# Adaptive-norm block with attention and experts: values' rows turned once a batch, maxima of two heads by one instruction, exponentials of one head from three banks

## The chip, the cores and the metric

The kernel runs on one core of one Trainium2 chip. The metric is device time in microseconds for one execution, the median of several runs. The engines of a core work side by side and meet by semaphores: TensorE (PE) for matrix products, VectorE (DVE), ScalarE (ACT), GpSimd (POOL), and SyncE (SP), which here issues most DMAs. TensorE writes its results to PSUM, eight banks of 128 x 512 numbers of 32 bits.

## The reference

Eight batches of 512 tokens with 128 features. Attention has 16 heads of queries, but one head of keys and values (8 wide). Each token then goes to two of eight experts. Six modulation rows per batch come from a small product.

```python
mod = (silu(c) @ wmod)                       # sa, ca, ga, sb, cb, gb of each batch; |ga|, |gb| at least 0.25
h = layernorm(x) * (1 + ca) + sa
x = x + ga * attn(h, Wq, Wk, Wv)             # 16 heads of 8, one key/value head, softmax over 512 keys
h = layernorm(x) * (1 + cb) + sb
logits = h @ router_w.T                      # 8 experts, best two, softmax over the two
x = x + gb * sum_over_two(weight * (gelu(h @ w1.T + b1) @ w2.T + b2))
```

## The kernel before, in words

A first part (to about 77 us) normalizes the rows, projects them, and stores queries, keys and values as sums of three bf16 parts in memory. The part that the change touches begins at L777. It has two stages, with one instruction stream per engine, and their order is written out by hand.

Attention runs over 32 groups `g`: a batch `b = g // 4` and four heads (`G = 4`). A group has four steps `s` (128 keys each, or 128 queries for the maxima), and a step has four heads `j`. Softmax needs the maximum of each query, so the scores are made twice. `maximum(g + 2, s, j)` (L859) makes the scores of one head with queries on partitions, two groups ahead; `take_maximum` (L1131) reduces them on VectorE. At the start of a group `turn_maxima(g + 1)` (L871) transposes the maxima, VectorE copies them out (`take_turned`, L1136), POOL splits them into three bf16 parts (`split`, L1273), and SP writes these as extra rows into the query operand `Q` (`shift`, L780). Then `scores(g, s, u)` (L877) makes the scores with keys on partitions, already lessened by the maxima, for a pair of heads into banks 0 and 1 or 2 and 3; ScalarE takes the exponentials of the pair (1024 columns, L1040); `values(g, s)` (L891) multiplies them with the values and a column of ones, adding up in bank 7. When a group is done, ScalarE copies bank 7 out (`out_of_bank`, L1029, tile `att_u`), TensorE transposes it in the next group (`back`, L901, four transposes), and VectorE divides by the sums (`normalize`, L1142).

Banks 4, 5 and 6 are a ring (`RING = 3`), used in the one order that `ring_order` (L568) writes: a maximum of one head each, the turned maxima, the turned sums, and for the routing of earlier batches the turned rows, logits and ranks. A unit waits until the unit three before it has been taken out (`wait_free`, L610).

The work of a finished batch is spread over the groups that follow (`batch_at`): adding the attention to `x` and new variances on POOL, the normalized rows on ScalarE, the turned rows and logits on TensorE, the best two on VectorE (`top_two`, 13 small operations that follow one another), ranks on TensorE, slots on POOL, and `route` (L727): indirect DMAs by POOL that write each token twice into `h_sorted`, by expert. The operands of batch `b + 1` are loaded by SP in the first group of batch `b` (`load_operands`, three blocks, with `shift` after the first).

The second stage runs over 78 tiles of 128 sorted rows, 55 for batches 0 to 5 and 23 for the last two. `number_tiles` (L735) works out on VectorE which expert each tile has; SP fills the ends of the experts' rows (`fill`, L787, eight DMAs) and loads the tiles. TensorE turns a tile (`turn_rows`), multiplies it up (`up`, L950) and down (`down`, L959); ScalarE does the gelu; VectorE copies the expert's weights, the turned tile and the target rows (`to_now`), and adds the bias (`results`, L1181) into one of `YD = 4` buffers `ys`; POOL scatters it (`scatter`, L1282). `results(t)` waits for the scatter that last used its buffer. The last batch's own work (its attention sums, variances, rows, top two, ranks, slots, routes) stands between the first 23 tiles. From tile 61 on the results of whole batches are read back, mixed (`mix`, L1195), added to `x` and stored.

## Time and profile before

| | |
|---|---|
| time, median of 3 runs | 764.7 us (763.53 to 764.84) |
| the profiled execution: time | 765.58 us |
| the profiled execution: span from first to last instruction | 763.8 us |
| busy in the span: PE, DVE, ACT, POOL | 615.2, 544.3, 444.6, 319.7 us |
| mean granted clock of TensorE | 0.947 |

Matmuls overlap, so a busy TensorE is not always one at its peak: a matmul of 128x512 is listed with some 0.38 us, but four of them, one per 32 rows, run at once. The time between the starts of neighbouring entries says more than the length of one.

### The profile page before, as it was taken

To read this page: it belongs to the slowest core of one execution; us is meant where nothing else is said; L and a number is where in the kernel's file an instruction comes from. 1 tells how busy PE (TensorE), PEld (TensorE's weight loads), DVE (VectorE), ACT (ScalarE), POOL (GpSimd) and SP (SyncE) were. 2 spreads that over 40 slices of the span, in tenths; PEclk is the share of its full clock that TensorE was granted. 3 is DMA by queue.
4 is the path that set the end of the run, shared out by engine and by line. 5 is a ranking of instruction groups with operands and counts; after the bars stand their busy time and mean duration, and the time that the engine had idled before them with its cause. 6 is when DMAs were issued, how large, how long until landed. Compare 5 with 4: busy or idle time off the path is not lost.

```text
span 763.8 us, 19470 instructions
## 1 busy us (share of the span) xinstructions
PE 615.2 (81%) x6890; PEld 337.7 (44%) x6890; DVE 544.3 (71%) x1273; ACT 444.6 (58%) x747; POOL 319.7 (42%) x523
## 2 busy tenths in 40 slices
PE   1283979999988988898898898898666868999970
PEld 1142223433333333333333333322556868998870
DVE  4992787998887987887887887866242645555872
ACT  1173256778667667667677677678242445655651
POOL 3554001042165165075165164163064364655671
PEclk9997799999999999999999999999695989999995
DMA  8434030020010010110110110001211122225524
GB/s 237 163 104 154 21 131 2 3 77 2 24 69 17 28 64 16 36 56 16 42 52 16 49 43 17 3 15 37 54 53 45 44 67 61 71 76 149 155 78 126
DMA packets 44342, 47.29 MB, mean 62 GB/s; under 512 B 9768, under 2 KB 39704, under 8 KB 43512
## 3 DMA queue, kind: packets, MB, share of 16 engines
q1 hardware_dynamic: 35544, 34.57, 14.7%
q0 software_dynamic: 4544, 9.38, 3.7%
q10 hardware_dynamic: 4160, 2.10, 1.1%
q8 instruction: 57, 0.93, 0.5%
q14 instruction: 37, 0.30, 0.1%
HBM read 30.30 MB, written 17.47 MB: 63 GB/s over the span
## 4 chain that ended last, share of the span: by engine, by line
PE 61%; DVE 9%; issue 9%; ACT 4%; DMA 3%; POOL 2%; SPq 1%; another core or an unknown queue 1%; POOLq 0%; DVEq 0%; ACTq 0%
PE ps L867 15%; PE ps L897 11%; PE ps L887 10%; PE ps L966 9%; PE ps L955 9%; DVE neg_max L1133 5%; PE ps L906 2%; DMA Q<-max_parts 1%; ACT P L1040 1%; PE ps L946 1%; PE ps L914 1%; PE ps L929 1%; ACT parts L1072 1%; DVE ln_stats L1158 1%
## 5 line engine op out<-in xcount | busy, mean ns | idle before, releaser
L1133 DVE TENSOR_REDUCE neg_max<-ps 128x1 f32<-128x512 f32 x512 | 328.2, 685 | 56.2 <-PE ps L867 48.7
L1040 ACT ACTIVATE P<-ps,zero 128x1024 f32<-128x1024 f32 x256 | 277.5, 1114 | 125.8 <-PE ps L887 121.6
L867 PE MATMUL ps<-K,Q 128*32 128x512 bf16 x2048 | 189.9, 388 | 28.9 <-DVE neg_max L1133 13.8
L887 PE MATMUL ps<-Q,K 128*32 128x512 bf16 x2048 | 155.3, 381 | 7.7 <-DMA Q<-max_parts 4.9
L1072 ACT ACTIVATE parts<-ps,parts 128x128 f32<-128x128 f32 x312 | 89.1, 371 | 95.0 <-PE ps L955 68.1
L897 PE MATMUL ps<-P,V 128*32 128x512 f32 x1024 | 132.9, 596 | 0.9 <-ACT P L1040 0.9
L1286 POOL DMA_INDIRECT y_rows<-parts,to_now x78 | 82.5, 1058 | 104.1 <-DVE to_now L1178 85.3
L867 PEld LDWEIGHTS ps<-K,Q 128*32 128x32 bf16 x2048 | 53.1, 95 | 145.3 <-DVE neg_max L1133 81.2
L955 PE MATMUL ps<-parts 128*128 128x128 f32 x624 | 89.3, 289 | 13.4 <-issue 13.3
L966 PE MATMUL ps<-W,parts 128*128 x624 | 88.2, 287 | 8.9 <-ACT parts L1072 8.7
L70 POOL CAST max_parts<-neg_max_T 16x128 bf16<-16x128 f32 x32 | 9.0, 281 | 193.4 <-DVE neg_max_T L1140 191.9
L955 PEld LDWEIGHTS ps<-parts 128*128 128x128 f32 x624 | 81.7, 204 | 16.3 <-issue 16.1
L966 PEld LDWEIGHTS ps<-W,parts 128*128 128x128 f32 x624 | 80.5, 201 | 10.5 <-issue 10.4
L887 PEld LDWEIGHTS ps<-Q,K 128*32 128x32 bf16 x2048 | 50.8, 96 | 70.1 <-issue 20.7
L732 POOL DMA_INDIRECT h_sorted<-diag,slot x64 | 64.6, 1010 | 28.6 <-issue 12.2
L1186 DVE TENSOR_TENSOR parts<-ps,parts 128x128 f32<-128x128 f32 x78 | 22.5, 289 | 53.7 <-PE ps L966 35.8
L1167 DVE COPY parts<-W 128x644 f32 x78 | 40.0, 513 | 24.3 <-PE ps L955 9.5
L897 PEld LDWEIGHTS ps<-P,V 128*32 128x32 f32 x1024 | 31.5, 110 | 20.7 <-ACT P L1040 2.8
L1174 DVE COPY parts<-ps 128x128 f32<-128x128 f32 x78 | 22.0, 282 | 12.5 <-PE ps L946 11.6
L946 PE MATMUL ps<-consts,xs 128*128 128x128 f32 x78 | 22.6, 290 | 8.5 <-DMA xs<-h_sorted 7.8
L906 PE MATMUL ps<-consts,att_u 128*128 128x128 f32 x128 | 21.2, 289 | 7.5 <-ACT rk L1065 7.5
L401 POOL TENSOR_TENSOR parts<-rest,parts 128x512 bf16<-128x512 f32 (+1 forms) x16 | 18.5, 1173 | 20.5 <-ACT parts L386 20.5
(163 smaller groups left out, 534.8 us busy)
## 6 DMA issues: line engine op xcount, KB each, us to landing
Q<-q_parts SPq DMA_DIRECT2D x24, 384.0 KB
xs<-h_sorted SPq DMA_DIRECT2D x78, 65.0 KB
W<-w_t SPq DMA_DIRECT2D x2, 2048.0 KB, 11.0
Q<-y_rows SPq DMA_DIRECT2D x8, 512.0 KB
q_parts<-parts SPq DMA_DIRECT2D x8, 384.0 KB
X<-x ACTq DMA_DIRECT2D x4, 512.0 KB, 8.3
out<-Q SPq DMA_DIRECT2D x8, 256.0 KB, 4.0
Q<-max_parts SPq DMA_DIRECT2D x96, 4.0 KB
```

The source lines that it names most:

```text
L732: eng.indirect_dma_start(h_sorted[chunk_of(b)], bass.IndirectOffsetOnAxis(ap=slot[p][:, k, t:t + 1], axis=0), hs[p][:, t, :], None).then_i ...
L867: ins = eng.matmul(ring_bank(*unit)[QUAD * q:QUAD * (q + 1), :], Q[buffer_of(g)][:, g % NG * G + j, at:at + QUAD], K[buffer_of(g)][:, 0, : ...
L887: ins = eng.matmul(bank(2 * u + j)[QUAD * q:QUAD * (q + 1), :], K[p][:, 1, at:at + QUAD], Q[p][:, g % NG * G + 2 * u + j, :], start=True, ...
L897: ins = eng.matmul(bank(7)[QUAD * j:QUAD * (j + 1), :], V[buffer_of(g)][:, s, :], P[s % 2][:, j, :], start=(s == 0), stop=(s == T - 1), ti ...
L906: ins = eng.transpose(ring_bank("sums turned", g)[:, 128 * t:128 * (t + 1)], att_u[g % 2][:, 128 * t:128 * (t + 1)], ident)
L955: ins = eng.matmul(bank(t % UD)[:, TS * c:TS * (c + 1)], w1_now[t % HD][:, 128 * c:128 * (c + 1)], xsT[t % HD], start=True, stop=True)
L966: ins = eng.matmul(bank(DOWN_BANK[t % 2])[:, 0:D], hid[t % HD][:, c, :], W2[:, bass.ds(e, 1), c, :].rearrange("p a d -> p (a d)"), start=( ...
L1040: nc.scalar.activation(P[s % 2][:, 2 * u:2 * u + 2, :], bank(2 * u, 2).rearrange("p (j t) -> p j t", j=2), ACT.Exp, bias=zero[:], scale=SC ...
L1072: nc.scalar.activation(hid[t % HD][:, c, :], bank(t % UD)[:, TS * c:TS * (c + 1)], ACT.Gelu, bias=w1_now[t % HD][:, F + c:F + c + 1]).then ...
L1133: eng.tensor_reduce(neg_max[g % 2][:, j * T + s:j * T + s + 1], ring_bank("maximum", g, s, j), AX.X, ALU.max, negate=True).then_inc(ring_u ...
L1167: eng.tensor_copy(w1_now[t % HD], W1[:, bass.ds(e, 1), :].rearrange("p a d -> p (a d)")).then_inc(w_copied, 1)
L1286: eng.indirect_dma_start(y_rows, bass.IndirectOffsetOnAxis(ap=to_now[t % XD][:], axis=0), ys[t % YD], None).then_inc(scattered[t % YD], 16)
```

## The change

In the attention stage:

- One unit of the ring is now a pair of banks, the ring has two of them (banks 3 and 4, 5 and 6), and a maximum is made for two heads into both banks and reduced by one VectorE instruction of 128x1024.
- Scores and exponentials go head by head through banks 0, 1 and 2 (`SCORES = 3`): 512 exponentials of 512 columns instead of 256 of 1024.
- `back` and `normalize` per group are gone. SP moves the four heads' value rows and sums of each group by five DMAs into `heads_T` and `sums_T` (`regroup`). Once a batch TensorE turns the sums (`turn_sums`, four transposes of 16 rows) and the heads (`turn_heads`, four of 128 rows); VectorE takes reciprocals, ScalarE copies the heads, and `add_attention` does the division as a third operation.
- The turned maxima are copied out by ScalarE. Copies of the routing's units stand on ScalarE ahead of a step's exponentials, and their matmuls on TensorE ahead of the values.

In the tiles: eight buffers `ys` instead of four; `number_tiles(0)` before group 30's work instead of after it, with `fill(0)` ahead of the last regroupings; the last batches' work at other tiles (list below); `mix` and the last batches' sums by 128 tokens instead of by batch.

Tiles after which the last batches' work stands, before and after. TensorE: value turn of the last group ahead of tile 0, `turn_sums` 3 and `turn_heads` 5 after; ranks of batch 6 at 0, then 1; `turn_batch` 8, then 15; `logits` 10, then 18; ranks of batch 7 at 14, then 24. VectorE: `add_attention` 1, then 7; slots of batch 6 at 2, then 3; `stats` 2, then 8; `rows` 8, then 12; `top_two` 12, then 21; slots of batch 7 at 16, then 27; `number_tiles(1)` 18, then 30; `weigh` 22, then 33. POOL: variance and root 2, then 9; routes of batch 6 at 3 to 6, then 4 to 7; routes of batch 7 at 17 to 20, then 28 to 31.

```diff
-        RING = 3
+        RING = 2
+        SCORES = 3
+        REGROUPS = (G + 1) * 16
-        XD, YD, HD, UD = 8, 4, 4, 3
+        XD, YD, HD, UD = 8, 8, 4, 3
...
+                        if s == 2 and j == 1 and batch_at(g, 0) is not None:
+                            units.append(("sums turned", batch_at(g, 0)))
+                        if s == 2 and j == 3 and batch_at(g, 0) is not None:
+                            units.append(("heads turned", batch_at(g, 0)))
...
+            wait_taken(eng, "heads turned", b)
+            wait_taken(eng, "sums turned", b)
+            by_head = att[b % 2][:].rearrange("p t (h d) -> p t h d", h=NH)
+            own.link(eng.tensor_tensor(by_head, by_head, recip[b % 2][:, :, :, None].to_broadcast([128, T, NH, DK]), ALU.mult))
             own.link(eng.tensor_tensor(gated[:], att[b % 2][:], ga, ALU.mult))
...
+                def regroup(g):
+                    b, m = g // NG, g % NG
+                    eng.wait_ge(att_out, START + g + 1)
+                    if m == 0 and b >= 2:
+                        wait_full(eng, "heads turned", b - 2)
+                    for j in range(G):
+                        at = (m * G + j) * DK
+                        eng.dma_start(heads_T[b % 2][at:at + DK, :], att_u[g % 2][QUAD * j:QUAD * j + DK, :]).then_inc(regrouped[g % 2], 16)
+                    eng.dma_start(sums_T[b % 2][m * G:(m + 1) * G, :], att_u[g % 2][DK:128:QUAD, :]).then_inc(regrouped[g % 2], 16)
...
                 load_operands(eng, 1, 1, batch_loaded, 0, 3)
+                eng.wait_ge(row_out, START + B)
...
                         load_operands(eng, b, b % 2, batch_loaded, 0, 1)
+                    if g > 0 and g + 1 < GROUPS:
+                        regroup(g - 1)
                     if g + 1 < GROUPS:
                         shift(g + 1)
...
+                fill(0)
+                regroup(GROUPS - 2)
                 for t in range(NTILES):
                     load_tile(t)
+                    if t == 1:
+                        regroup(GROUPS - 1)
...
+                def scores(g, s, j):
+                    p, n = buffer_of(g), (g * T + s) * G + j
+                    if s == 0 and j == 0:
+                        eng.wait_ge(shift_loaded[g % 2], START + (g // 2 + 1) * 48)
+                    if n >= SCORES:
+                        eng.wait_ge(exp_done, START + n - SCORES + 1)
...
+                def turn_sums(b):
+                    for p in (0, 1):
+                        eng.wait_ge(regrouped[p], START + (b + 1) * (NG // 2) * REGROUPS)
+                    wait_free(eng, "sums turned", b)
+                    for t in range(T):
+                        ins = eng.transpose(ring_bank("sums turned", b)[:, NH * t:NH * (t + 1)],
+                                            sums_T[b % 2][:, 128 * t:128 * (t + 1)], ident[0:NH, 0:NH])
...
-                            if g + 2 < GROUPS:
+                            if j % 2 == 0 and g + 2 < GROUPS:
                                 maximum(g + 2, s, j)
                             if j % 2 == 0:
-                                scores(g, s, j // 2)
+                                scores(g, s, j)
+                                scores(g, s, j + 1)
+                            if s == 2 and j == 1 and batch_at(g, 0) is not None:
+                                turn_sums(batch_at(g, 0))
+                            if s == 2 and j == 3 and batch_at(g, 0) is not None:
+                                turn_heads(batch_at(g, 0))
...
                             if s > 0 and j == G - 1:
                                 values(g, s - 1)
...
+                            if s == 3 and u == 0 and batch_at(g, 0) is not None:
+                                heads_out(batch_at(g, 0))
+                            if s == 0 and u == 0 and batch_at(g, 3) is not None:
+                                turned(batch_at(g, 3))
+                            if s == 2 and u == 0 and batch_at(g, 3) is not None:
+                                logits_out(batch_at(g, 3))
+                            if s == 2 and u == 0 and batch_at(g, 4) is not None:
+                                ranks_out(batch_at(g, 4))
+                            exponentials(g, s, 2 * u)
+                            exponentials(g, s, 2 * u + 1)
                             if s == 0 and u == 0 and g > 0:
                                 out_of_bank(g - 1)
+                            if s == 0 and u == 0 and g + 1 < GROUPS:
+                                maxima_out(g + 1)
...
-                    eng.tensor_reduce(neg_max[g % 2][:, j * T + s:j * T + s + 1], ring_bank("maximum", g, s, j), AX.X, ALU.max,
+                    eng.tensor_reduce(neg_max[g % 2][:].rearrange("p (j t) -> p j t", j=G)[:, j:j + 2, s],
+                                      pair_banks("maximum", g, s, j).rearrange("p (n k) -> p n k", n=2), AX.X, ALU.max,
...
+                    if g == GROUPS - 2:
+                        number_tiles(eng, 0)
                     for s in range(T):
...
-                            if s == 0 and j == 3 and batch_at(g, 1) is not None:
+                            if s == 1 and j == 3 and batch_at(g, 1) is not None:
                                 stats(batch_at(g, 1))
...
+                        eng.wait_ge(first_done, START + b * T + t + 1)
...
+                    for t in range(T):
+                        eng.wait_ge(mix_own, START + b * MIX_OPS + t + 1)
+                        eng.tensor_tensor(res[p][:, t, :], res[p][:, t, :], mod_row[:, b, GB, :], ALU.mult).then_inc(mix_own, 1)
```

## Rows read from the trace of the kernel before

**Rows 1.** By stage: length; busy and count of PE, PEld, DVE, ACT, POOL; clock; DMA.

```profile
119.20:153.80 34.60, 34.60 (x496) 13.86 (x495) 32.18 (x57) 27.32 (x28) 4.21 (x12) 1.00 0.01 3
204.30:484.50 280.20, 252.46 (x3381) 97.20 (x3380) 231.99 (x466) 193.58 (x216) 125.11 (x265) 1.00 0.11 37
533.60:540.60 7.00, 0.01 (x1) 0.04 (x1) 0.74 (x2) 1.84 (x2) 0.00 (x0) 0.65 0.14 38
540.60:743.00 202.40, 169.77 (x1350) 164.04 (x1350) 114.77 (x400) 100.84 (x347) 108.34 (x112) 0.91 0.28 79
```

**Rows 2.** Groups by line, 120 to 520 us: busy us, mean ns; idle before, releasers.

```profile
L1133 DVE TENSOR_REDUCE neg_max<-ps 128x1 f32<-128x512 f32 x462 | 297.2, 685 | 37.2 <-PE ps L867 29.9 <-PE ps L906 1.9 <-PE ps L921 0.6
L1040 ACT ACTIVATE P<-ps,zero 128x1024 f32<-128x1024 f32 x238 | 258.3, 1113 | 115.7 <-PE ps L887 111.5 <-PE ps L897 3.9
...
L1033 ACT COPY att_u<-ps 128x512 f32<-128x512 f32 x29 | 16.9, 584 | 0.0
...
L929 PE MATMUL ps<-rw,diag 128*128 128x8 f32 x48 | 6.2, 255 | 0.2
```

**Rows 3.** Timeline of a plain group: start, length, engine, line, tiles, count.

```profile
131.31 4.92 DVE L1133 TENSOR_REDUCE neg_max<-ps 128x1 f32<-128x512 f32 x8
...
135.41 0.66 PE L906 MATMUL ps<-consts,att_u 128*128 128x128 f32 x4
135.99 0.40 PE L867 MATMUL ps<-K,Q 128*32 128x512 bf16 x4
```

**Rows 4.** Timeline of the first group of a batch (group 12).

```profile
316.14 0.76 SPq L163 DMA_DIRECT2D Q<-q_parts  x1
...
317.44 0.35 SPq L169 DMA_DIRECT2D V<-v_cols  x1
...
319.49 1.80 SPq L785 DMA_DIRECT2D Q<-max_parts  x3
...
324.35 0.63 PE L906 MATMUL ps<-consts,att_u 128*128 128x128 f32 x4 [1.26 <-ACT rk L1065]
```

**Rows 5.** DMA issues by line: count, KB each, us from issue to landing.

```profile
cT<-c_t SPq DMA_DIRECT2D x1, 4.0 KB, 1.7
```

**Rows 6.** Timeline: the shift of group 1, and the scores that wait for it.

```profile
104.75 1.82 SPq L785 DMA_DIRECT2D Q<-max_parts  x3
...
115.96 1.04 PE L887 MATMUL ps<-Q,K 128*32 128x512 bf16 x8 [4.89 <-DMA Q<-max_parts]
```

**Rows 7.** Timeline of the end: POOL adds a batch's rows.

```profile
752.74 1.26 POOL L1293 TENSOR_TENSOR Q<-Q,X 128x512 f32<-128x512 f32 x1 [7.38 <-DVE Q L1205]
```

**Rows 8.** Timeline of the seam: numbering begins, fills, first load of tiles.

```profile
517.83 0.21 DVE L744 TENSOR_TENSOR upto<-consts 128x64 f32<-128x64 f32 x1
...
526.64 9.64 SPq L792 DMA_DIRECT2D h_sorted<-fill_rows  x8
...
538.58 5.96 SPq L806 DMA_DIRECT2D xs<-h_sorted  x6
```

**Rows 9.** Stretches of the tiles, L1186 alone (a result each): DVE, clock, DMA.

```profile
540.50:551.50 11.00, 0.29 (x1) 0.60 0.25 61
...
564.00:595.00 31.00, 1.57 (x6) 0.67 0.16 48
...
611.00:624.00 13.00, 0.57 (x2) 0.74 0.22 62
...
645.00:700.00 55.00, 8.10 (x28) 1.00 0.27 76
```

**Rows 10.** Waits of VectorE in the tiles: us in total, times, longest.

```profile
DVE parts L1186 <- remote: 14.2, 4, 5.3
```

**Rows 11.** Timeline of POOL among the tiles.

```profile
557.68 0.20 POOL L636 TENSOR_TENSOR newton<-ln_stats 128x4 f32<-128x4 f32 x1 [0.96 <-DVE ln_stats L1158]
...
562.80 0.20 POOL L655 TENSOR_TENSOR shift<-less_mean,rstd 128x4 f32<-128x4 f32 x1
...
571.65 0.96 POOL L1286 DMA_INDIRECT y_rows<-parts,to_now  x1 [0.30 <-issue]
```

More of the change, by code:

```diff
@@ L516, in adaln_block @@
         xsT = [carved(parts[p], in_parts, 1156, TS) for p in range(HD)]
-        ys = [carved(parts[p], in_parts, 1284, D) for p in range(YD)]
+        ys = [sb(f"ys{p}", [128, D]) for p in range(YD)]
         CD = 4
@@ L537, in adaln_block @@
         shift_loaded = [sem(f"shift_loaded{p}") for p in (0, 1)]
+        regrouped = [sem(f"regrouped{p}") for p in (0, 1)]
         routed = [sem(f"routed{p}") for p in (0, 1)]
@@ L568, in ring_order @@
         def ring_order():
-            units = [("maximum", 0, n // G, n % G) for n in range(G * T)] + [("maxima turned", 0)]
-            units += [("maximum", 1, n // G, n % G) for n in range(G * T)]
+            units = [("maximum", 0, n // G, n % G) for n in range(0, G * T, 2)] + [("maxima turned", 0)]
+            units += [("maximum", 1, n // G, n % G) for n in range(0, G * T, 2)]
             for g in range(GROUPS):
@@ L578, in ring_order @@
                             units.append(("maxima turned", g + 1))
-                        if s == 2 and j == 1 and g > 0:
-                            units.append(("sums turned", g - 1))
+                        if s == 2 and j == 1 and batch_at(g, 0) is not None:
+                            units.append(("sums turned", batch_at(g, 0)))
+                        if s == 2 and j == 3 and batch_at(g, 0) is not None:
+                            units.append(("heads turned", batch_at(g, 0)))
+                        if s == 3 and j == 3 and batch_at(g, 2) is not None:
+                            units.append(("rows turned", batch_at(g, 2)))
@@ L581, in ring_order @@
+                        if s == 1 and j == 3 and batch_at(g, 3) is not None:
+                            units.append(("logits", batch_at(g, 3)))
                         if s == 1 and j == 3 and batch_at(g, 4) is not None:
                             units.append(("ranks", batch_at(g, 4)))
-                        if s == 3 and j == 3 and batch_at(g, 2) is not None:
-                            units.append(("rows turned", batch_at(g, 2)))
-                        if s == 1 and j == 1 and batch_at(g, 3) is not None:
-                            units.append(("logits", batch_at(g, 3)))
@@ L587, in ring_order @@
-            return units + [("sums turned", GROUPS - 1)]
-        COPIED = ("rows turned", "logits", "ranks")
+            return units
+        COPIED = ("maxima turned", "heads turned", "rows turned", "logits", "ranks")
         UNITS = ring_order()
-        LATE_UNITS = [("ranks", LAST - 1), ("rows turned", LAST), ("logits", LAST), ("ranks", LAST)]
+        LATE_UNITS = [("ranks", LAST - 1), ("sums turned", LAST), ("heads turned", LAST), ("rows turned", LAST), ("logits", LAST), ("ranks", LAST)]
@@ L864, in maximum @@
                     wait_free(eng, *unit)
+                    for n in range(2):
+                        for q in range(128 // QUAD):
+                            at = 128 * s + QUAD * q
+                            ins = eng.matmul(pair_banks(*unit)[QUAD * q:QUAD * (q + 1), S * n:S * (n + 1)],
+                                             Q[buffer_of(g)][:, g % NG * G + j + n, at:at + QUAD],
+                                             K[buffer_of(g)][:, 0, :], start=True, stop=True, tile_position=(0, QUAD * q))
@@ new lines, in maximum, with turn_maxima @@
+                    ins.then_inc(ring_full, 1)
+                def turn_maxima(g):
+                    wait_taken(eng, "maximum", g, T - 1, G - 2)
+                    wait_free(eng, "maxima turned", g)
+                    eng.transpose(ring_bank("maxima turned", g)[0:G * T, 0:128], neg_max[g % 2][:], ident).then_inc(ring_full, 1)
+                def scores(g, s, j):
[4 more added lines that the diff above has]
+                        eng.wait_ge(exp_done, START + n - SCORES + 1)
@@ L1007, in _ @@
                 up(0)
-                back(GROUPS - 1)
-                wait_taken(eng, "sums turned", GROUPS - 1)
                 for t in range(NTILES):
```

234 lines of the change are left out of this document (110 added, 124 removed).

## The prediction

> **What bounds the kernel now.** I read the span by stage first [rows 1]. It has three long parts: attention (100 to 533.6 us, 32 groups), a seam of 7.0 us in which TensorE does nothing, and the expert tiles (540.6 to 743, 78 tiles). The copies of the value sums out of bank 7 mark the groups. The three plain groups from 119.2 take 34.6 us, 11.53 each, and TensorE is busy for all of it, VectorE for 32.2. The twenty groups of five batches from 204.3 take 280.2 us, 14.0 each, or 56.0 for a batch, with TensorE busy for 252.5. So a batch costs 56.0 - 4 x 11.53 = 9.9 us over plain groups, in stalls more than in work: the work that a batch adds to TensorE is the row turn and the ranks (four matmuls each of the turned kind, 0.58) and the logits (eight matmuls of 255 ns at most, 1.0) [rows 2, 3], 2.2 us in all. 7.7 us a batch are waits. One of them is seen in [rows 4]: the value turn waits 1.26 us for ScalarE's copy of the ranks, which sits behind an exponential, since turn and ranks use the same ring of banks.
>
> **The change in the attention part.** (a) Value turns. Each group loses `back`: four transposes, 135.41 to 135.99, 0.58 us of a full engine [rows 3]. A batch gets `turn_sums` and `turn_heads` in their place: four matmuls of 16 rows, not in the trace, between 0 and 0.58 (I take 0.5, by the count of instructions), and four of the same kind, 0.58. TensorE's own work per batch goes from 46.1 + 2.2 = 48.3 to 4 x (11.53 - 0.58) + 2.2 + 1.1 = 47.1 us.
>
> (b) VectorE. A maximum of 128x512 takes 685 ns alone [rows 2] and 4.92 / 8 = 0.615 us in a row of eight [rows 3]. One of 128x1024 isn't in the trace: at most two single ones, 1.37, and at least two in a row less the 0.07 by which they overlap, 1.16. ScalarE's rows say what size does: 1024 columns 1113 ns, 512 columns 584, so the fixed part is about 55 ns there. I take 1.25: 8 x 1.25 = 10.0 a group for 16 x 0.615 = 9.8. It buys nothing by itself; what VectorE wins is the copy of the turned maxima (to ScalarE) and the two operations of `normalize`. It has 11.0 us a group, and is not the bound except where 13 operations of the top two follow one another; there I leave 1.0 us per batch.
>
> (c) ScalarE. 256 exponentials of 1113 ns become 512 of 584 (the copy of the same shape) [rows 2], 14 us more over the span if nothing overlaps, and it takes over the copies of maxima and heads. A group: 16 x 0.584 + 0.584 + some 0.3 = 10.2 us, under 11.0, so TensorE hides it. If that cover goes, each further us per group is 30 us.
>
> (d) The order. Copies of ranks, logits and rows now stand before the exponentials, and the turns before the values, so the wait of [rows 4] has no cause left. Against that, the ring falls from three banks to two slots, and all of it is served in order.
>
> (e) Regrouping on SP's queue: five DMAs per group, 160 in all, ahead of `shift(g + 1)`. Three of them take 1.80 us to issue, so five take 3.0 [rows 4]. In a plain group SP waits for POOL anyway and the shift is wanted 11 us later: no cost. In the first group of a batch the order is load block 0, regroup, shift, other blocks. The load starts 2 us into the group and takes 1.6 to issue [rows 4], so the last regroup is issued at 6.6. A small DMA lands 1.7 us after its start on an idle queue [rows 5], hence at 8.3. `turn_sums` stands at s = 2, j = 1, some 5.5 us of plain work and the ranks' 0.6 into the group, 6.3 with the ends. TensorE then waits in its queue, with the next maxima, scores and values behind it, and VectorE and ScalarE starve: 2.0 us a batch. The bounds are 0 and 5: with a whole batch load in front, three such DMAs issued at 104.75 held TensorE until 115.96, 9.4 us past their issue, and one block of three would be 3.1 in place of 1.7 [rows 6], and it may start late. The Trainium skill (DMA: Bandwidth & Descriptors, "Anatomy of one DMA") puts a fixed cost of about 2.0 us on every DMA, its semaphore included, which speaks against 160 small ones. The trace has 1.7 for one; by 2.0 the wait would be 2.3 and the sum 2 us higher.
>
> (f) POOL. `add_attention` gains a multiplication of 128x512, 1.26 by the row of the same shape [rows 7], once a batch, and starts later, since the heads come at s = 3. `split(g + 2)` is queued behind it, and `stats`, which VectorE now meets at s = 1 in place of s = 0, waits for it. The heads are out some 9.5 us into the group and three operations take 4, so POOL is done by 2.5 us into the next, `split` takes 2 more, and the shift is wanted at 11: covered by POOL's idle time, at a price of 1.3 a batch if that were gone.
>
> A batch then takes 47.1 + 2.0 (regroup) + 1.0 (VectorE) = 50.1 where it took 56.0: 5.9 less, and -29.5 over five. Plain groups 1 to 3: 3 x 0.58 = -1.7. Groups 4 to 7 (one batch with less in it, 50.5 us): -1.5. Groups 28 to 31 (49.1 us, half without maxima): -3. Before 119.2: 0, as the wait to 115.96 hangs on the load and stays. Attention: -35.7.
>
> **The seam.** `number_tiles(0)` starts at 517.83 and lets SP fill at 526.64, eight DMAs for 9.64 us; the first tile is asked for at 538.58, and attention had ended at 533.6 [rows 1, 8]. The change puts it ahead of group 30's work, some 6 us earlier; its inputs come from group 28. Of the 7.0 us I take 5.5 off: -5.5, with 0 and -7 as bounds.
>
> **The expert tiles.** A tile takes 55 / 28 = 1.96 us where nothing disturbs it. Three stretches are far from that [rows 9]: 11.0 us for 1 result at the start, 31.0 for 6 (19.2 too many), 13.0 for 2 (9.1 too many), all at a granted clock of 0.60 to 0.74, partly at the lower level (1.2 GHz), where the free stretch has 1.00 (2.4 GHz), so a wait costs twice. In the second VectorE waits for a scatter to have left its buffer, 14.2 us in four waits [rows 10]. The reason is POOL's queue: one indirect DMA takes 0.96 + 0.30 = 1.26 [rows 11]. A tile with two routes takes 3.8, 1.8 over the pace, 7.4 over four tiles, and variance and root another 5.3 (557.68 to 563.0). That makes 12.7 us of lateness against four `ys` buffers, 4 x 1.96 = 7.8. With eight, results could be 15.7 late; then `to_now`, checked for the tile six back, is first, at 11.8, and the last batch's variance comes after the routes rather than before, with two tiles to recover. The scatter waits mostly go; the last batch's own work on VectorE and ScalarE stays. I take 8 in place of 19.2, 5 in place of 9.1 (numbering the tiles is still a chain on VectorE), and 4.5 off at the start (the value turn and its normalization between tiles go, TensorE arrives warmer): -20, with -5 and -30 as bounds. The tail's mix by tile instead of by batch lets VectorE's work and POOL's 1.26 [rows 7] overlap for two batches, at four times the instructions: -1, with +1 and -2 as bounds.
>
> **Sum.** -35.7 - 5.5 - 20 - 1 = -62.2 on the profiled execution's span of 763.8, 701.6; what lies around it is 1.8 (its time 765.6), which is 0.9 over the median of the runs. 701.6 + 1.8 - 0.9 = 702.5.
>
> **Rivals.** *The ring stalls as much as before*: two slots in order, each held by a copy on a fuller ScalarE. Of the waits only a third goes, 2.5 us a batch instead of 5.9, and the ends of attention give 3 less: 702.5 + 17 + 3 = 722. For it: all three engines lie within 10% of each other. Against it: the causes seen are of order. *POOL stays the bound among the tiles*: the routes' lateness is the same, deeper buffers only move it; the tiles give 5: 718. For it: 11.8 us of cover against 11.3. *Slower*: ScalarE's copy of the turned maxima comes behind two exponentials and the copy of the sums. It has to be out by the time TensorE writes the third pair, 2.8 us into a group; by my count it ends at 2.75. If it slips by more than 2.0 us in each of 31 groups, the whole gain is gone; at 3 us it is 702.5 + 93 = 796. Against it: now the same copy by VectorE is late in batch groups alone. *The pair does nothing of what is meant*: the double maximum costs 1.37, VectorE becomes the bound at 11.0 a group and each batch's chains add 3 us, 20 over seven batches: 723.
>
> **How the numbers follow.** My forecast 0.64 (its own range 686 to 716), the ring 0.12, POOL 0.11, the dear pair 0.04, slower 0.09. The low end, 684, has the regroup wait at 0 and the tiles at their bound; the high end, 738, has two of the milder rivals together. That leaves 0.06 below and 0.13 above. 0.2% is about what a measurement can tell: faster 0.90, same 0.01, slower 0.09.
>
> **What would show it.** Plain groups of 11.0 us; a batch near 50; a wait of TensorE's `turn_sums` for a DMA of some 2 us where a batch is loaded; a double maximum of 1.25; a seam under 2 us; no VectorE wait for a scatter over 3 us. I am wrong if TensorE waits in every group for the ring, if the wait for the regrouped rows is over 5 us, or if the stretch of the last batch still takes 30 us for 6 tiles.

## The result and the profile after

The changed kernel takes 790.0 us (median, 781.7 to 796.5) where the kernel before, beside it, takes 765.9: a ratio of 1.030, with an interval from 1.026 to 1.035. Forecast were 702.5 us. The profiled execution of after has a span of 789.9 us, 26.1 more than before.

| stage (profiled executions) | before | forecast | after |
|---|---|---|---|
| last copy of value sums starts (attention's end) | 533.6 | -35.7 | 568.0 (+34.4) |
| from there to the first expert result | 15.8 | -10.0 (seam 5.5, start 4.5) | 11.0 (-4.8) |
| first to last expert result | 192.7 | -15.5 | 189.6 (-3.1) |
| from there to the end | 21.7 | -1.0 | 21.2 (-0.5) |

So the attention is 70 us off, and the rest 18. The same stretches as in [rows 1], of after: three plain groups, five batches, the start of the tiles, and the tiles (length; busy time and count of PE, PEld, DVE, ACT and POOL; granted clock; DMA share; GB/s).

```profile
121.60:156.50 34.90, 34.90 (x488) 12.34 (x491) 28.28 (x24) 30.88 (x55) 4.19 (x12) 0.99 0.05 9
212.80:512.20 299.40, 259.34 (x3341) 96.50 (x3340) 208.16 (x251) 221.80 (x401) 129.87 (x270) 0.96 0.13 40
568.00:579.00 11.00, 5.34 (x28) 4.94 (x29) 1.66 (x7) 4.15 (x10) 0.00 (x0) 0.74 0.13 32
579.00:768.30 189.30, 160.46 (x1328) 156.02 (x1326) 112.55 (x409) 98.89 (x340) 110.68 (x112) 0.93 0.28 83
```

A plain group has not become shorter, and a batch takes 59.9 us instead of 56.0, with the clock at 0.96 where it was 1.00. The groups by line of 120 to 560 us answer to [rows 2]:

```profile
L1090 ACT ACTIVATE P<-ps,zero 128x512 f32<-128x512 f32 x488 | 299.1, 688 | 107.0 <-PE ps L919 98.0 <-issue 3.7 <-remote 2.6
L1202 DVE TENSOR_REDUCE neg_max<-ps 128x2 f32<-128x1024 f32 x231 | 276.0, 1222 | 111.2 <-PE ps L899 103.6 <-issue 3.7 <-PE ps L962 2.5
...
L1082 ACT COPY att_u<-ps 128x512 f32<-128x512 f32 x31 | 18.2, 586 | 0.8 <-PE ps L929 0.8
```

The double maximum takes 1222 ns, as forecast. The exponential of 512 columns is listed with 688, not with the 584 of the copy; in a row they overlap, so that 488 keep ScalarE busy for 299.1 us, 0.61 each. Now the first group of a batch (group 16; the rows of [rows 4] are of this group too, by the count of the copies of value sums, and not of group 12): SP's queue, then TensorE (start, length, engine, line; in brackets the idle time before).

```profile
330.86 0.77 SPq L163 DMA_DIRECT2D Q<-q_parts  x1
...
332.57 2.73 SPq L807 DMA_DIRECT2D diag<-att_u  x4
335.34 0.53 SPq L808 DMA_DIRECT2D sums_T<-att_u  x1
...
337.34 0.61 PE L919 MATMUL ps<-Q,K 128*32 128x512 bf16 x8
340.03 0.39 PE L939 MATMUL ps<-consts,sums_T 16*128 16x16 f32 x4 [2.08 <-issue]
...
341.52 1.12 PE L947 MATMUL ps<-consts,diag 128*128 128x128 f32 x4
342.56 1.94 PE L929 MATMUL ps<-P,V 128*32 128x512 f32 x8
```

TensorE stands at the turn of the sums (L939) until 4.7 us after the last regrouping was issued, behind the first block of the load. (The trace names no releaser for this wait; that it is the regrouped rows, an experiment below shows.) Then the heads' turn takes 1.12 instead of 0.66 [rows 3], and the values 1.94 instead of the 1.03 of a plain group. Not every such wait is followed by slow products; in group 8 it is longer, and the values take 1.07:

```profile
222.41 0.39 PE L939 MATMUL ps<-consts,sums_T 16*128 16x16 f32 x4 [2.61 <-issue]
...
224.29 1.07 PE L929 MATMUL ps<-P,V 128*32 128x512 f32 x8
```

Two stretches of 20 us in which such a wait falls, with the clock third from the end (before: 1.00 in each of 120 to 520 us), and waits in 120 to 515 us (total, times, longest; PEld are TensorE's loads of weights, which open a product):

```profile
160.00:180.00 20.00, 15.25 (x189) 5.73 (x181) 10.93 (x12) 11.83 (x21) 5.04 (x7) 0.83 0.20 68
340.00:360.00 20.00, 17.85 (x217) 6.78 (x221) 13.17 (x15) 12.82 (x23) 12.73 (x25) 0.87 0.17 59
```

```profile
PEld ps L919 <- ACT P L1090: 70.8, 113, 2.8
...
PE ps L919 <- ACT P L1090: 20.7, 17, 2.3
...
PE ps L939 <- issue: 16.8, 6, 4.7
```

The first two lines are scores held by an exponential, the third is the turn of the sums: 2.8 us in each of the six batches that stand behind a load, where I took 2.0. Group 28, the first of the last batch, has no load in front of its regrouping, and there TensorE does not wait at the turn.

### The profile page after: what moved, and what is told of

Its sections match the earlier page's. It is cut to its first block, busy times and chain, and to the rows that moved or that the text cites. A ratio compares the mean times of both kernels' runs of the same rounds, so it can differ in the third digit from the quotient of the medians.

```text
span 789.9 us, 19457 instructions
## 1 busy us (share of the span) xinstructions
PE 631.4 (80%) x6826; PEld 334.1 (42%) x6826; DVE 505.0 (64%) x954; ACT 488.9 (62%) x1043; POOL 331.6 (42%) x536
## 3 DMA queue, kind: packets, MB, share of 16 engines
q1 hardware_dynamic: 37848, 36.94, 15.8%
## 4 chain that ended last, share of the span: by engine, by line
PE 60%; DVE 9%; issue 8%; ACT 6%; POOL 2%; DMA 2%; another core or an unknown queue 1%; SPq 1%; DVEq 0%; POOLq 0%; ACTq 0%
PE ps L919 14%; PE ps L899 13%; PE ps L929 12%; PE ps L996 8%; PE ps L1007 7%; DVE neg_max L1202 7%; ACT P L1090 3%; ACT parts L1133 1%; DMA Q<-max_parts 1%; PE ps L955 1%; PE ps L970 1%; PE ps L987 1%; POOL y_rows L1345 1%; PE ps L947 1%
## 5 line engine op out<-in xcount | busy, mean ns | idle before, releaser
L1202 DVE TENSOR_REDUCE neg_max<-ps 128x2 f32<-128x1024 f32 x256 | 305.5, 1222 | 127.3 <-PE ps L899 119.5
L1090 ACT ACTIVATE P<-ps,zero 128x512 f32<-128x512 f32 x512 | 313.6, 689 | 111.7 <-PE ps L919 102.7
L919 PE MATMUL ps<-Q,K 128*32 128x512 bf16 x2048 | 180.5, 395 | 30.4 <-ACT P L1090 26.7
L899 PE MATMUL ps<-K,Q 128*32 128x512 bf16 x2048 | 163.0, 397 | 18.0 <-PEq L328 10.6
L929 PE MATMUL ps<-P,V 128*32 128x512 f32 x1024 | 140.6, 626 | 0.5 <-ACT P L1090 0.5
L1345 POOL DMA_INDIRECT y_rows<-ys,to_now x78 | 86.7, 1111 | 97.9 <-DVE to_now L1238 80.7
L919 PEld LDWEIGHTS ps<-Q,K 128*32 128x32 bf16 x2048 | 55.7, 98 | 139.9 <-ACT P L1090 89.9
L899 PEld LDWEIGHTS ps<-K,Q 128*32 128x32 bf16 x2048 | 47.6, 98 | 121.6 <-issue 64.2
L1246 DVE TENSOR_TENSOR ys<-ps,parts 128x128 f32<-128x128 f32 x78 | 22.5, 289 | 52.6 <-PE ps L1007 37.8
L401 POOL TENSOR_TENSOR parts<-rest,parts 128x512 bf16<-128x512 f32 (+1 forms) x16 | 18.4, 1172 | 24.5 <-ACT parts L386 24.5
L1234 DVE COPY parts<-ps 128x128 f32<-128x128 f32 x78 | 21.9, 281 | 10.2 <-PE ps L987 9.9
L342 DVE TENSOR_SCALAR xn<-X,ln_mean,ln_rstd 128x128 f32<-128x128 f32 x32 | 26.0, 979 | 0.2
```

What stands on the lines that cost most here:

```text
L899: ins = eng.matmul(pair_banks(*unit)[QUAD * q:QUAD * (q + 1), S * n:S * (n + 1)], Q[buffer_of(g)][:, g % NG * G + j + n, at:at + QUAD], K[ ...
L919: ins = eng.matmul(bank(n % SCORES)[QUAD * q:QUAD * (q + 1), :], K[p][:, 1, at:at + QUAD], Q[p][:, g % NG * G + j, :], start=True, stop=Tr ...
L929: ins = eng.matmul(bank(7)[QUAD * j:QUAD * (j + 1), :], V[buffer_of(g)][:, s, :], P[s % 2][:, j, :], start=(s == 0), stop=(s == T - 1), ti ...
L1090: nc.scalar.activation(P[s % 2][:, j, :], bank(n % SCORES), ACT.Exp, bias=zero[:], scale=SCALE).then_inc(exp_done, 1)
L1202: eng.tensor_reduce(neg_max[g % 2][:].rearrange("p (j t) -> p j t", j=G)[:, j:j + 2, s], pair_banks("maximum", g, s, j).rearrange("p (n k) ...
L1345: eng.indirect_dma_start(y_rows, bass.IndirectOffsetOnAxis(ap=to_now[t % XD][:], axis=0), ys[t % YD][:], None).then_inc(scattered[t % YD], 16)
```

## Experiments

Theories: A, the split exponentials make ScalarE late; B, the regrouping DMAs hold TensorE and the clock falls behind the wait; C, the ring of two slots is too coarse. The edits are shown shortened: lines are drawn together, `...` stands for what is left out, and the comments are mine.

**One edit in the kernel before: split exponentials.**

```diff
-nc.scalar.activation(P[s % 2][:, 2 * u:2 * u + 2, :], bank(2 * u, 2)..., ACT.Exp, ...)
+for j in (2 * u, 2 * u + 1):
+    nc.scalar.activation(P[s % 2][:, j, :], bank(j), ACT.Exp, ...)
```

> The kernel before, with one edit: each exponential of 1024 columns is two of 512. Theory A (ScalarE: 512 exponentials of 689 ns instead of 256 of 1113 make ScalarE the late engine wherever a batch adds copies to it): the attention part gets 15 to 25 us longer, 780 to 790 in all, with TensorE's waits for the exponentials up from 15 us to over 60. Theory B (the regrouping DMAs hold TensorE at the turn of the sums, and it is slow afterwards) and theory C (the ring of two pairs): neither is in this kernel, so it stays within 5 us of the kernel before.

Measured: 771.8 us, a ratio of 1.008 (1.006 to 1.011). A alone costs 6.5 us here by the ratio, a third of what A asked for, and TensorE's waits for the exponentials are 3.0 us in all (1.3 before), not over 60. A plain group takes 11.62 us for 11.48. This kernel's TensorE still has `back` to do meanwhile, and its scores have four banks instead of three; which of the two covers the exponentials isn't shown.

**Regrouping ahead of the load.**

```diff
+if g > 0 and g + 1 < GROUPS: regroup(g - 1)
 if refill: load_operands(eng, b, b % 2, batch_loaded, 0, 1)
-if g > 0 and g + 1 < GROUPS: regroup(g - 1)
```

> The kernel after, with the regrouping of the last group put ahead of the first block of the batch's load on SP's queue, so that its five DMAs meet an idle queue. Theory B: the wait of 2 to 5 us at the turn of the sums goes in each of six batches, and the lower clock behind it: 790 becomes 765 to 775. Theories A and C: the wait is replaced by another one, and the time stays within 4 us of the kernel after.

Measured: 762.8 us (ratio to before 0.999, 0.996 to 1.002): 27 us under after by the medians, more than B asked for. (Its profiled execution is 9 us over the median, so only single groups are read from it.) The first group of a batch, again group 16:

```profile
321.19 2.74 SPq L807 DMA_DIRECT2D diag<-att_u  x4
323.97 0.53 SPq L808 DMA_DIRECT2D sums_T<-att_u  x1
324.54 0.74 SPq L163 DMA_DIRECT2D Q<-q_parts  x1
...
327.49 0.42 PE L939 MATMUL ps<-consts,sums_T 16*128 16x16 f32 x4
```

The same DMAs on an empty queue are there in time: TensorE does not wait at the turn, 3.5 us after the last issue. Group 4 goes from 19.15 to 14.2 us, the first groups of the five batches from 18.2 to 15.9 on average.

**Loads of tiles ahead of the last regrouping.** In after, SP issues only tiles 0 and 1 before `regroup(31)`, which waits for the end of attention:

```profile
563.74 1.55 SPq L830 DMA_DIRECT2D xs<-h_sorted  x2
568.63 2.75 SPq L807 DMA_DIRECT2D diag<-att_u  x4
571.42 0.53 SPq L808 DMA_DIRECT2D sums_T<-att_u  x1
573.23 2.60 SPq L830 DMA_DIRECT2D xs<-h_sorted  x3
...
575.11 0.47 PE L987 MATMUL ps<-consts,xs 128*128 128x128 f32 x1 [5.29 <-DMA xs<-h_sorted]
```

```diff
-if t == 1: regroup(GROUPS - 1)
+if t == XD - 1: regroup(GROUPS - 1)
```

> The kernel after, with the regrouping of the last group issued after the loads of tiles 0 to 7 instead of 0 and 1. In the kernel after the loads of tiles 2 and up stand behind it until 573.2, and the first result comes 11.0 us after the end of attention. If that queue order is the price of the seam, the first result comes 5 to 7 us after the end of attention and the whole takes 4 to 6 us less, 785; if POOL's queue sets the pace of the tiles anyway, the tiles give it back and the time stays.

Measured: 773.5 us (1.015, 1.008 to 1.023). The first result comes 4.4 us after attention's end instead of 11.0, and from attention's end to the end of the kernel it is 212.1 us instead of 221.9. The rest of the difference to after lies in its attention, which this edit doesn't touch: it ends at 561.5 instead of 568.0, so some 6 us come and go between executions.

**Pairs of exponentials and single maxima back.**

```diff
-RING, SCORES = 2, 3      # pairs of banks for maxima, one bank per exponential
+RING, SCORES = 3, 4      # one bank per maximum, two banks per exponential
```

> The kernel after, with the maxima one by one from a ring of three banks and the exponentials in pairs from four banks, as in the kernel before; the turn once a batch, the order of the copies and the tiles stay as in the kernel after. Theories A and C together: attention ends before that of the kernel before (520 to 530 instead of 568) and the whole takes 735 to 750. Theory B alone: the waits for the regrouped rows are still there, and it takes 775 or more.

Measured: 761.1 us (0.994, 0.990 to 0.997). Neither theory's number: a plain group falls to 10.8 us, more than the removal of `back` promised (11.53 - 0.58), and the second and third group of a batch from 14.2 and 14.9 to 11.9 and 13.2; but the first keeps 18.4, since the regrouping still stands behind the load.

**All three edits.**

> The kernel after with three edits at once: pairs of exponentials and single maxima as in the kernel before, the regrouping ahead of the batch's load, and the tile loads ahead of the last regrouping. If the three are separate causes, the plain group keeps its 10.85 us, the first group of a batch goes from 18.4 to about 15.5 and the seam is short: 740 (730 to 750), faster than both kernels. If the stall at the turn is only handed on to another wait, it stays at 755 to 762.

Measured: 738.6 us (0.969, 0.964 to 0.974), faster than both kernels. Its groups of a batch take 15.0, 11.9, 13.1 and 12.4 us, and the clock, 0.96 over the five batches of after, stays up over those of this kernel:

```profile
204.90:466.80 261.90, 245.16 (x3341) 93.84 (x3340) 217.22 (x411) 199.04 (x241) 130.08 (x270) 1.00 0.14 45
```

Over the same batches it is 0.97 in the other two kernels that still wait at the turn (tile loads first, pairs back) and 1.00 in the two below that don't; with the regrouping alone put first it was 0.98.

**A and C apart,** both with the regrouping ahead of the load. First single maxima from four banks, exponentials split; then pairs of maxima, exponentials of half the columns (the right half of the scores is left out).

```diff
-RING = 2                 # pairs of banks 3-4 and 5-6
+RING = 4                 # banks 3, 4, 5, 6, one maximum each
```

> The kernel after with the regrouping ahead of the load, and with single maxima from a ring of four banks in place of pairs from two slots; the exponentials stay split, from three banks. If the ring of two slots is what makes the second and third group of a batch 14.2 and 14.6 us long (theory C), they fall to 12 and 13.2 as where both were undone, and the whole takes 745 to 750. If it is the split exponentials (theory A), they stay within 0.4 us and the whole at 760 to 765.

```diff
-nc.scalar.activation(P[s % 2][:, j, :], bank(n % SCORES), ACT.Exp, ...)
+nc.scalar.activation(P[s % 2][:, j, 0:S // 2], bank(n % SCORES)[:, 0:S // 2], ACT.Exp, ...)
```

> The kernel after with the regrouping ahead of the load, and each exponential of 256 columns instead of 512 (the right half of the scores is left out, except in the first two steps). ScalarE gets some 3 us per group back. Theory A: the second and third group of a batch fall to 12 and 13.2 us, the plain group to 11 or less, and the whole takes 740 to 750. Theory C: the ring of two slots still holds TensorE, the groups stay within 0.5 us and the whole at 757 to 763.

Measured: 750.2 us (0.986, 0.980 to 0.991) and 747.6 (0.979, 0.976 to 0.983). The whole time of each is about what its own theory asked for. The groups bear that out in part: from 14.2 and 14.6 with the regrouping first, the second and third group of a batch go to 12.5 and 14.5 with single maxima (12 and 13.2 were asked) and to 12.4 and 13.8 with short exponentials. So A and C are not rivals: either relief takes off part of the same waits. They differ in the plain group: with split exponentials it stays at 11.4 us however the maxima are taken, and with short ones it is 10.9. Where the split costs is seen in a step of a plain group, TensorE's values (four heads, one step) and ScalarE in after, and TensorE's values in the kernel with all three edits:

```profile
134.49 3.58 ACT L1090 ACTIVATE P<-ps,zero 128x512 f32<-128x512 f32 x6
...
136.62 1.03 PE L929 MATMUL ps<-P,V 128*32 128x512 f32 x8
...
138.41 2.42 ACT L1090 ACTIVATE P<-ps,zero 128x512 f32<-128x512 f32 x4 [0.34 <-PE ps L919]
...
139.38 1.03 PE L929 MATMUL ps<-P,V 128*32 128x512 f32 x8
```

```profile
146.00 1.03 PE L925 MATMUL ps<-P,V 128*32 128x512 f32 x8
...
148.58 1.03 PE L925 MATMUL ps<-P,V 128*32 128x512 f32 x8
```

A step takes 2.76 us with split exponentials, 2.42 of ScalarE's work and 0.34 of its waiting for the next scores, which in turn wait for one of three banks; with pairs it takes 2.58. Four steps make 0.7 us a group.

**Turning once a group again,** in the kernel with all three edits:

```diff
-turn_sums(b); turn_heads(b); regroup(g); take_sums(b)   # once a batch
+back(g - 1); normalize(g - 1)                           # once a group, as before
```

> As the kernel with all three edits, but the values are turned once a group as in the kernel before (four transposes, reciprocal and product on VectorE, no regrouping DMAs). If turning once a batch is worth what the four transposes take, 0.58 us of TensorE in 31 groups less 1.1 per batch, this kernel is 8 to 12 us slower than that one, 750. If the wait at the turn of the sums eats this, the two are within 3 us, or this one is the faster.

> The kernel with all three edits once more, beside the next one on one chip, in more rounds: 738, about 3% under the kernel before.

> The kernel with all three edits and the values turned once a group, once more beside the one above. If turning once a batch pays as forecast (0.58 us of TensorE per group less 1.1 per batch, 10 us), it is 8 us or more slower than the one above; by the first comparison, where the two were 1 us apart, it is within 3 us.

Measured: 739.8 us (0.971, 0.968 to 0.975), then side by side once more 738.0 (0.965, 0.960 to 0.970) with the turn once a batch and 743.5 (0.970, 0.966 to 0.974) with it once a group. So it pays 1 to 5 us by these medians, with intervals that overlap, and not 10. Plain groups pay as forecast: 11.48 us once a group, 10.78 once a batch. In a batch most of it is lost again: 52.8 and 53.5 against 52.4 and 52.6. The kernel that turns once a group has the change's order of copies and turns, and its tiles; so these two together are worth 22 us.

**The tiles.** Six kernels, each the one with all three edits and one thing more (the fourth has the third's edit as well).

```diff
-XD, YD, HD, UD = 8, 8, 4, 3
+XD, YD, HD, UD = 8, 4, 4, 3
```

> The kernel with all three edits, with four result buffers among the tiles instead of eight. By the prediction's reading of the tiles the four scatter waits of VectorE (14.2 us in the kernel before) are what the deeper ring removes: 8 to 12 us slower, 747 to 751. If POOL's queue itself sets the pace in those stretches, the buffers only move the wait: within 3 us of 739.

```diff
-if 4 <= t < 4 + T: route(eng, LAST - 1, t - 4)
+if t in (4, 7, 10, 13): route(eng, LAST - 1, (t - 4) // 3)     # LAST alike, from 28
```

> The kernel with all three edits, with the four pairs of routing DMAs of each of the last two batches behind every third tile on POOL's queue instead of every one. A tile with a pair of routes costs POOL 3.8 us, three tiles with one pair 6.4, against a pace of 1.96 per tile. If bursts on POOL's queue make the two slow stretches of the tiles (20 us instead of 10 each), they shorten by 6 to 10 us in all, 730 to 733. If these stretches come from the last batch's own chains on VectorE and ScalarE, it stays within 3 us of 739.

Measured: 737.4 us (0.964, 0.959 to 0.970) with four buffers, and 743.4 (0.970, 0.964 to 0.975) with the routes apart. Neither is what the prediction's reading of the tiles asked for. VectorE's waits for a landing are alike with eight buffers (after; 10.6 and 14.4 us in the two executions with all three edits) and four:

```profile
DVE ys L1246 <- remote: 10.0, 3, 6.5
```

```profile
DVE ys L1240 <- remote: 8.7, 4, 4.6
```

```diff
-if t == 30: number_tiles(eng, 1)
+if 30 <= t < 30 + META_OPS: next(numbering)                    # one operation per tile
```

> The kernel with all three edits, with the 18 operations that number the last tiles one per tile (tiles 30 to 47) on VectorE instead of all behind tile 30. In the kernel before and in this one they take 4.7 us in a row while TensorE idles, and its matrix products are at half the rate after that. If such chains make the slow stretches, tiles 30 to 35 fall from 22 us to 15 and the whole from 738 to 731 (728 to 734). If not, it stays within 3 us.

> As the kernel before this one in the list, and the last batch's choice of the best two, 13 operations behind tile 21, two per tile instead (tiles 21 to 27), with all that follows from it four tiles later. If chains on VectorE make the slow stretches: another 2 to 4 us, 727 to 731. If not: 735 to 741.

Measured: 745.9 (0.971, 0.968 to 0.975) and 747.2 us (0.972, 0.969 to 0.976) on a chip on which the kernel before takes 769.2; by the ratio no gain from either. The ratio alone doesn't settle it, since the numbering now ends later, the fills and loads of the last 23 tiles with it, and TensorE waits there:

```profile
668.38 0.47 PE L1006 MATMUL ps<-consts,xs 128*128 128x128 f32 x1 [7.45 <-DMA xs<-h_sorted]
```

(In the second it waits 10.6 us there.) But the stretch itself has not fallen: tiles 26 to 36 take 31.9 us with the numbering apart, as without. In the second kernel, where the routes, the table reload and the slots had moved by four tiles, the slow stretch moved to tiles 31 to 41. So two kernels moved one each.

```diff
-if 28 <= t < 28 + T: route(eng, LAST, t - 28)
+if 40 <= t < 40 + T: route(eng, LAST, t - 40)
```

> The kernel with all three edits, with the last batch's four pairs of routing DMAs behind tiles 40 to 43 instead of 28 to 31. If the slow stretch hangs on the routing DMAs in POOL's queue, tiles 30 to 35 fall from 22 us to 12 or less and tiles 40 to 45 rise from 10 to about 20, the whole unchanged. If it hangs on the table reload and the numbering, which stay at tile 30, tiles 30 to 35 still take 20 us or more.

```diff
-if t == 30:                        # preload Exp, share, preload Gelu
+if t == 45:
```

> The kernel with all three edits, with the exponential of the last batch's two best and its two table loads (2.9 us of ScalarE) behind tile 45 instead of tile 30. If the stretch hangs on them, tiles 30 to 35 fall by 3 us or more and tiles 45 to 50 rise by as much; if on the routing DMAs, tiles 30 to 35 stay at 21 to 22 us and the others within 1 us.

Measured: 748.9 us (0.979, 0.959 to 1.000) and 742.2 (0.970, 0.952 to 0.989). The results alone (VectorE's busy time and their count, then the clock), in two stretches that begin 78 and 112 us after attention's end. First the kernel with all three edits, then with the routes later:

```profile
592.90:622.90 30.00, 2.60 (x9) 0.83 0.20 60
626.90:659.90 33.00, 4.65 (x16) 1.00 0.26 73
```

```profile
601.40:631.40 30.00, 3.45 (x12) 0.94 0.19 54
635.40:668.40 33.00, 2.60 (x9) 0.79 0.22 66
```

Where the routes stand, some 30 us give 9 results; where they have gone, 12, and 16 in an undisturbed stretch. Five tiles after tile 40 take 19.9 us instead of 9.6, five after tile 30 14.7 instead of 17.7. The table reload changes little: 31.7 us for tiles 26 to 36 instead of 31.9, and 11.4 instead of 9.5 for the five after tile 45. So the routing DMAs carry a good part of the slow stretch: 5.6 us went where they left (tiles 26 to 36) and 13.8 came where they now stand (41 to 51). It is not a free result buffer that is waited for (four do as well as eight), nor the chains in VectorE's own queue. The engine that stands is ScalarE. With the numbering apart, and then with the routes later, an up product (L1015, L992) and the gelu that reads it (L1152, L1129; `x8` are two tiles):

```profile
606.95 1.06 PE L1015 MATMUL ps<-parts 128*128 128x128 f32 x8
...
617.89 2.18 ACT L1152 ACTIVATE parts<-ps,parts 128x128 f32<-128x128 f32 x8 [8.39 <-remote]
```

```profile
640.12 1.06 PE L992 MATMUL ps<-parts 128*128 128x128 f32 x8
...
647.42 1.14 ACT L1129 ACTIVATE parts<-ps,parts 128x128 f32<-128x128 f32 x4 [6.91 <-remote]
```

The program lets the gelu wait for this product and for the down product of four tiles before, and both were done. (In the two executions with all three edits ScalarE stands 8.35 and 8.46 us at the same tiles.) What it stood for, the trace calls remote, a landing whose issuer it doesn't know; which one isn't shown. The other slow place among these tiles, 9.7 us before the result of tile 12 in the kernel with all three edits, is plain: the gelu of that tile stands in ScalarE's queue behind the last batch's normalized rows, and these wait for POOL's small operations:

```profile
557.47 1.65 ACT L1095 ACTIVATE diag<-X,shift,rstd 128x128 f32<-128x128 f32 x4 [6.16 <-POOL shift L664]
```

What each part is worth, worked out from the ratios above times 764 us, in the order in which the kernels undo them:

| step | whole time |
|---|---|
| kernel before | 764 |
| order of copies and turns, and the tiles; values still turned once a group | 742 (-22) |
| values turned once a batch, regrouping ahead of the load | 739 (-3, within the intervals) |
| exponentials split, through three banks instead of four, and the last regrouping ahead of the tile loads | 753 (+14, some 4 of it the tile loads, by 222.5 us after attention's end instead of 218.6) |
| maxima in pairs, two slots | 763 (+10) |
| regrouping behind the first block of the load (kernel after) | 787 (+24) |

Each step is taken in the presence of those above it; alone they differ, as the first experiment shows (+6.5 for the split).

## Why the prediction was wrong, point by point

The steps that failed, by the table above: (e) priced the wait at the turn and nothing behind it (24 us hang on that order of the queue); (c) let TensorE hide the split exponentials (about 10 of the 14); (b) took the pairs of maxima as free and (d) the ring of two slots (10); the seam left the last regrouping out (some 4). The other 36 us, 739 against 702.5, are for the most part gains that did not come: in the second execution of the kernel with all three edits attention ends at 514.9 us where 497.9 were forecast, and the tiles take 192.8 us from the first to the last result where 177.2 were.

**(a) Turning once a batch.** The price was right (0.70 us per plain group measured, 0.58 forecast), but in after it can't be seen, since (c) took it back: 11.42 us instead of 10.95.

**(b) Double maximum.** 1222 ns for 1.25: right as a duration. What failed is "it buys nothing by itself", read as "it costs nothing". A pair holds two banks until both maxima are out, and every small unit takes a whole slot of the two; with single maxima from the same four banks the time is 10 us less. The sum priced the instruction and left its buffer out. The ring stood among the rivals, at 20 us and a chance of 0.12; a run bears it out for half of that, and by the size of its units: the copies on ScalarE stayed as they were in that run.

**(c) Split exponentials.** The step that failed is "so TensorE hides it". ScalarE's work in a plain group was about right, 10.3 us (30.88 / 3 above) for 10.2, though by luck, since "512 of 584 (the copy of the same shape)" took the wrong row. An exponential is listed with 688 to 690 ns for 512 columns, 470 for 256 (the half ones) and 1113 for 1024: about 0.83 ns a column and a fixed 0.26 us, where I had worked out 0.055 by mixing a copy with an exponential. But in a row they overlap: two more of them lengthen a row of four from 2.42 to 3.58 us, 0.58 each, which is near the copy's 584. By ScalarE's busy time (299.1 us for 488; 258.3 for 238 [rows 2]) 256 more instructions are 36 us, where I had 14. The Trainium skill (VectorE: DVE Perf Modes, "The TRN2 errata") gives ScalarE reading PSUM 172 cycles per instruction and one per column at 1.2 GHz, an estimate of 570 ns for 512 columns and of 37 us for 256 more instructions: 118 ns under the length in the list, but the trace agrees with it for exponentials in a row (0.58 us, and 36). I did not weigh it. What "TensorE hides it" left out is that scores wait for banks, 113 times in the waits above: three banks with four exponentials a step make a loop of both engines, 2.76 us a step, in which ScalarE itself stands for 0.34. How much of this is the split and how much the step from four banks to three, no run separates; shorter exponentials through three banks give a plain group of 10.9.

**(d) The order.** "No cause left" was too much: 7.7 us of waits a batch were to go. The kernel that turns once a group, with the new order, has batches of 52.8 and 53.5 us against 56.0, with plain groups as before: about 3 of the 7.7 went. With all three edits a batch has no wait at the turn; my sum without that wait is 48.1, and it takes 52.5. So some 4 us of a batch's waits are left, and no run here undoes them.

**(e) The regroup wait.** Its place was right, and the wait was 2.8 us instead of 2.0, inside the bounds of 0 and 5. What was left out is what follows a wait: slow matrix products, a clock of 0.82 in the first and 0.91 in four of the other five first groups behind a load (1.00 in the fifth, group 8). The step behind the regrouping costs 24 us, 4.0 for each of the six batches whose regrouping stands behind a load, and the six waits are 16.8 of it. The Trainium skill (TensorE: Matmul & The Clock Gate, "HAM oscillation") describes such a loop, in which waits for DMAs keep throwing the array back to the lower clock; the trace agrees in five of the six groups, and the clock is 1.00 over all five batches of the kernel with all three edits. I had cited the cost of one DMA and not this; and the section that I cited for that cost is about DMAs that GpSimd issues, while these are SP's. I had also seen the remedy without using it: the queue order was written out in (e).

**(f) POOL.** This held: among TensorE's waits of 120 to 515 us in after none is for the rows of `shift`.

**The seam.** `number_tiles` did come earlier, but the five DMAs of the last regrouping, priced at nothing elsewhere, stand in front of the tile loads. Every move past SP's queue was to be counted, and this one was not. With them moved, 11.4 of the 15.8 us go, more than the 10 forecast.

**The tiles.** The step that failed is the reading of "remote" in [rows 10] as a scatter buffer. Eight buffers were to hide the lateness, worth most of the 15.5; they are worth nothing that the runs can tell (737.4 us with four, 738.0 and 738.6 with eight). POOL as the bound, the second rival, is nearest, since the routes' cost moves with them, but the engine that stands for them is ScalarE. "Variance and root another 5.3" was a right cause with the wrong path: not by the buffers, but through ScalarE's queue.

**The slower rival** named 796, close to the 790 measured, and by the wrong mechanism: ScalarE's copy of the turned maxima is in time in plain groups. TensorE's waits there are the exponentials.

**The signs that I had named.** Plain groups of 11.0 (11.4), a batch near 50 (59.9), a wait of 2 us at the turn (2.8), a maximum of 1.25 (1.22), a seam under 2 (first result 11.0 us after attention), no wait for a landing over 3 us (6.5). The forecast of 0.09 for slower was too low: four edits each costed at nothing, or by a row of another operation, all erred the same way.

## What to carry to other kernels

Take an instruction's cost from rows of the same operation, not the same shape, and where many follow one another from how far they stand apart, not from the length of one. Price a larger unit by the buffers it holds, not only by its own length, and ask of two engines in a loop how many buffers lie between them. Where an engine is full, count a wait with what comes after it, and order a queue so that the small transfers that someone waits for stand ahead of the large ones that nobody waits for yet.

## What the runs showed of the hardware

- The exponential of 128 rows is listed with 470, 689 and 1113 ns for 256, 512 and 1024 columns, a copy of 512 with 586; in a row, exponentials of 512 columns follow one another at 0.58 us.
- Behind one block of a batch's load, five small regrouping DMAs let TensorE go on 4.7 us after the last issue; on an empty queue it did not have to wait 3.5 us after it.
- A wait of TensorE of 2.1 us was followed by matrix products at about half the rate (values 1.94 us for 1.03), at a granted clock of 0.87 over 20 us. Five of six such waits (2.1 to 4.7 us) show a lower clock in their group, one of 2.6 us doesn't; in three kernels without them the clock is 1.00 over the same batches.
